# A padded last key tile: 63 of its 65 keys held twice, its value product in two matmuls

## The chip, the core and the metric

The kernel runs on one core of a Trainium2 chip. Its engines are TensorE (PE in the profile, with its weight loads as PEld), VectorE (DVE), ScalarE (ACT), GpSimd (POOL) and SyncE (SP), which issues most transfers. The metric is the device time of one execution in microseconds, the median of several runs.

## The reference

One transformer block: layer norm and self-attention, layer norm and cross-attention on a context of 1601 keys, layer norm and a gated feed-forward. The change touches the cross-attention only.

```python
# B = 8 batches, 256 queries, 1601 context keys, 16 heads of 64, D_MODEL = 128, D_COND = 96
def _attention(x, cond, wq, wk, wv, wo, bo):
    q = (x @ wq).reshape(B, Sq, N_HEADS, D_HEAD)
    k = (cond @ wk).reshape(B, Sk, N_HEADS, D_HEAD)
    v = (cond @ wv).reshape(B, Sk, N_HEADS, D_HEAD)
    attn = jnp.einsum("bqhd,bkhd->bhqk", q, k) * D_HEAD ** (-0.5)
    attn = jax.nn.softmax(attn, axis=-1)
    out = jnp.einsum("bhqk,bkhd->bqhd", attn, v).reshape(B, Sq, N_HEADS * D_HEAD)
    return out @ wo + bo
h = _layernorm(x, g1, b1); x = _attention(h, h, wq1, wk1, wv1, wo1, bo1) + x
h = _layernorm(x, g2, b2); x = _attention(h, ctx_768, wq2, wk2, wv2, wo2, bo2) + x
h = _layernorm(x, g3, b3)
a, gate = jnp.split(h @ w_ff1 + b_ff1, 2, axis=-1)
return a * jax.nn.gelu(gate, approximate=False) @ w_ff2 + b_ff2 + x
```

## The kernel before

The weights are folded, so that a head's scores are a product of 96-wide queries with the raw context, and its value product is one with the raw context too; the output projection comes after. The kernel goes through a short stage for the weights, the self-attention, the cross-attention (by far the longest) and the feed-forward.

**Pairs and tiles.** Two heads of one batch make a pair; their 2 x 256 queries are the 512 columns of a matmul. A batch has 8 pairs, the cross stage 64. The 1601 keys lie in 13 tiles: twelve of 128 keys and a last one, tile 12, of 65 (`CLAST`). `pairs` writes out batches 0 and 7 and puts batches 1 to 6 in a hardware loop of three passes with two batches each, so there are two jumps back to the loop's head.

**High and low parts.** Each float32 operand is held as a rounded high part and the rest as a low part, and a product is three matmuls: high x high, high x low, low x high. In `scores` (L1305 to L1307) the weights are the context `ct_hi`, `ct_lo` with keys as output rows. In `values`, through the helper `three` (L1088 to L1090), the weights are the context with keys as rows, `cn_hi` and `cn_lo`; what moves are the exponentials `p_hi` and `p_lo`; all 39 matmuls of a pair add into one PSUM bank. Column 96 of `cn_hi` holds ones, so that the same product gives the softmax's denominator.

**One step of a pair.** In step t, PE does the scores of the tile three steps on, then what `plan` puts into the step (one or two maxima matmuls L1278 for the pair two on, the queries of that pair, the outputs L1238 of the pair before), and then the values of tile t. ACT takes two exponentials of each score tile, `p_32` (L691) and `p_hi` (L692), two steps ahead of the values. DVE makes `p_lo` (L956) one step ahead of them and reduces the maxima (L937). After tile 12, ACT copies the value bank (L609, `u_sb`), which frees it for the next pair.

**SP's queue.** SP works through one list per pair: in the first pair of a batch it loads the next batch's context (`load_context`, L439 and L440); then it waits for the negated maxima of the pair two on and issues four small transfers (L456) that put them into row 96 of `q_hi`.

**The context's parts.** In the sixth pair of a batch (`needs_prep`) PE transposes the next batch's context in the last four steps (L1103), ACT and DVE split it, and DVE writes one more column for the padded key count (L790). In the same pair POOL splits the untransposed context in `split_context`: one instruction over the twelve full tiles and one over tile 12 for each of `cn_hi` (L509) and `cn_lo` (L513). `vlo_done` counts two per batch.

Of the kernel before, what the change touches and what calls it, by code (L numbers as in the profile page):

```python
# [40 lines left out]
P = 128  # L41
# [36 lines left out]
class Stage:  # L78


    def __init__(self, name, nt, krows, drows, qrows, ahead, nq, mx_groups, mx_per_batch, ring):
        self.name = name
        self.nt = nt
        self.krows = krows
        self.drows = drows
# [36 lines left out]
def build(nc, x, ctx, w, out):  # L122
# [10 lines left out]
    SELF = Stage("self", QT, [P] * QT, P, P, 4, 4, 2, 0, [0, 1, 2, 0, 1, 2, 0, 1])  # L133
    CROSS = Stage("cross", CT, [P] * (CT - 1) + [sh.CLAST], DC + 1, DC, 2, 4, 16, 4,
# [3 lines left out]
    with ExitStack() as stack:  # L138
# [6 lines left out]
        def sem(name):  # L145
# [35 lines left out]
        cn_lo = sb("cn_lo", [P, 2, CT, DC + 2], F32R)  # L181
        q_hi = sb("q_hi", [P, 4, W], F32R)
# [44 lines left out]
                             "b_made", "b_copied"))  # L227
        wff_ready, wff_hi, wff_lo = sem("wff_ready"), sem("wff_hi"), sem("wff_lo")
        LN = ("var_ready", "rstd_made", "stat_step", "row_step", "z_made", "zt_ready")
        S = {}  # L230
        for st in STAGES:
            S[st.name] = {n: sem(f"{st.name}_{n}") for n in (
                "scores_ready", "exp_done", "plo_done", "pv_done", "q_ready", "qhi_done", "qlo_done",
                "mx_ready", "mx_read", "quarter_ready", "negm_ready", "u_copied", "out_ready", "rden_made",
                "out_read", "half_added", "pair_added", "batch_added", "zhi_done", "zlo_done", "chi_done", "vhi_done",
                "vlo_done") + LN}
# [154 lines left out]

        def width(n):

            return (len(CGROUPS[n]) - 1) * P + (sh.CLAST if n == len(CGROUPS) - 1 else P)
# [40 lines left out]
        def load_context(sp, b):  # L435
            full = (CT - 1) * P
            one = isinstance(b, int)
            src = ctx[b] if one else ctx[bass.ds(b, 1)].rearrange("o s d -> (o s) d")
            sp.dma_start(craw[:, 0:CT - 1, :], src[0:full, :].rearrange("(t p) d -> p t d", p=P)).then_inc(ctx_in, 16)  # L439
            sp.dma_start(craw[0:sh.CLAST, CT - 1, :], src[full:sh.SK, :]).then_inc(ctx_in, 16)  # L440

        def mrows(sp, st):
# [16 lines left out]
            def body(pr, last):  # L459
                if st is CROSS and pr.hp == 0 and not last:  # L460

                    sp.wait_ge(s["vlo_done"], 2 * pr.b + 2)
                    sp.wait_ge(s["mx_ready"], (pr.b + 1) * 4 + pr.b * 128)
                    load_context(sp, pr.b + 1)
                nxt = pr.next(st.ahead, last)
                if nxt:
                    row(nxt)

            for pr in ahead_pairs(st):
                row(pr)  # L470
# [31 lines left out]
        def split_context(pool, b, kp):  # L502
            s = S["cross"]
            pool.wait_ge(ctx_in, (b + 1) * 32)


            for n, (hi, t0, t1) in enumerate(((P, 0, CT - 1), (sh.CLAST, CT - 1, CT))):
                pool.wait_ge(s["vlo_done"], 2 * b + n)
                nc.gpsimd.tensor_tensor(out=cn_hi[0:hi, kp, t0:t1, 0:DC], in0=craw[0:hi, t0:t1, :],  # L509
                                        in1=zeros[0:hi, 0:t1 - t0, 0:1].to_broadcast([hi, t1 - t0, DC]),  # L510
                                        op=ALU.add).then_inc(s["vhi_done"], 1)
                pool.wait_ge(s["vhi_done"], 2 * b + n + 1)
                nc.gpsimd.tensor_tensor(out=cn_lo[0:hi, kp, t0:t1, 0:DC], in0=craw[0:hi, t0:t1, :],  # L513
                                        in1=cn_hi[0:hi, kp, t0:t1, 0:DC].bitcast(F32),
                                        op=ALU.subtract).then_inc(s["vlo_done"], 1)
# [260 lines left out]
        def _(dve):  # L776
            v = nc.vector

            def context_groups(groups, b, kp, banks=mx_ps):

                s = S["cross"]
                for n in groups:
# [5 lines left out]
                    if n == len(CGROUPS) - 1:  # L788

                        i = v.tensor_copy(ct_hi[0:DC, kp, sh.SK:sh.SK + 1], bank[0:DC, width(n) - 1:width(n)])  # L790
# [158 lines left out]
            def attention(st):  # L949
                s = S[st.name]  # L950

                def low_part(pr, t):
                    k, kr = st.slot(pr.hp, t), st.krows[t]
# [129 lines left out]
        def _(pe):  # L1083
# [8 lines left out]
            def context_groups(groups, b, kp, banks=mx_ps):  # L1092

                s = S["cross"]
                for n in groups:
                    if n == 0:
                        pe.wait_ge(ctx_in, (b + 1) * 32)
# [184 lines left out]
            def attention(st):  # L1282
# [197 lines left out]
```

## Time and profile before

| | |
|---|---|
| median of 3 runs | 1914.97 us (1914.57 to 1915.7) |
| the profiled execution | 1914.93 us |
| its span, first to last instruction | 1913.1 us |
| mean granted TensorE clock | 0.994 |
| PE busy | 1875.7 us (98%) |
| DVE busy | 1469.8 us (77%) |
| ACT busy | 1327.5 us (69%) |
| POOL busy | 286.9 us (15%) |
| HBM traffic | 6 GB/s over the span |

Busy time counts an engine's instructions of the program, overlaps once. A matmul's row gives a length of about 0.39 us for 512 columns, but the matmuls are pipelined; what one costs is the distance from its start to the next one's, and the timeline's first column has to be read for that. The 1.8 us between the span and the execution's time lie outside the instructions.

### The profile page before, as it was taken

What the parts mean: (1) busy time and instruction counts of PE and PEld (TensorE: products, weight loads), DVE (VectorE), ACT (ScalarE), POOL (GpSimd) and SP (SyncE); (2) the same over time, 40 slices, a digit from 0 to 9 for tenths busy, and PEclk for the clock granted to TensorE, in tenths of its full rate; (3) what the DMA queues carried; (4) which work ended last, traced back from release to release, by engine and by line L of the source; (5) the groups of instructions that cost most, each with busy time, mean ns of one, the idle gap of its engine ahead of it and who ended that gap; (6) DMA issues with size and microseconds to landing.
All of it is one profiled execution on the core that took longest, in us unless ns stands there. A gap on an engine that the chain in (4) does not pass through costs nothing.

```text
span 1913.1 us, 32400 instructions
## 1 busy us (share of the span) xinstructions
PE 1875.7 (98%) x9436; PEld 1522.3 (80%) x9436; DVE 1469.8 (77%) x2902; ACT 1327.5 (69%) x2783; POOL 286.9 (15%) x327
## 2 busy tenths in 40 slices
PE   7999999899999999999999999999999999999998
PEld 6888888778787777777777778777887878777776
DVE  4777777678878787878787878787878788777764
ACT  3788888666676776676666666766776776776772
POOL 1333333300100010001000100010001011101011
PEclk8999999999999999999999999999999999999999
DMA  4000000010000000000000000000000000000000
GB/s 122 2 2 1 0 0 1 1 30 1 1 5 10 1 1 14 1 1 1 15 1 1 2 14 1 1 1 15 1 1 1 14 1 1 1 1 1 1 1 22
DMA packets 97006, 14.17 MB, mean 7 GB/s; under 512 B 88976, under 2 KB 96016, under 8 KB 96848
## 3 DMA queue, kind: packets, MB, share of 16 engines
q1 hardware_dynamic: 94240, 11.90, 4.2%
q8 instruction: 78, 1.28, 0.3%
q10 hardware_dynamic: 2608, 0.34, 0.1%
q14 instruction: 80, 0.66, 0.1%
HBM read 10.89 MB, written 1.05 MB: 6 GB/s over the span
## 4 chain that ended last, share of the span: by engine, by line
PE 94%; DVE 3%; issue 1%; DMA 1%; ACT 1%; SPq 0%; DVEq 0%; POOL 0%; ACTq 0%
PE bank L1088 13%; PE bank L1089 13%; PE bank L1090 13%; PE bank L1305 11%; PE bank L1306 11%; PE bank L1307 11%; PE bank L1278 10%; PE bank L1238 6%; PE bank L1274 2%; DVE mxp L937 1%; DVE p_lo L956 1%; PE bank L1103 1%; PE bank L1450 1%; PE bank L1123 0%; DMA q_hi<-negm 0%
## 5 line engine op out<-in xcount | busy, mean ns | idle before, releaser
L691 ACT ACTIVATE p<-bank 128x512 f32<-128x512 f32 (+1 forms) x960 | 581.3, 606 | 304.6 <-PE bank L1307 304.1
L937 DVE TENSOR_REDUCE mxp<-bank 128x1 f32<-128x400 f32 (+1 forms) x1024 | 559.0, 570 | 191.2 <-PE bank L1278 171.8
L956 DVE TENSOR_TENSOR p_lo<-p,p_hi 128x512 fp32r<-128x512 f32 (+1 forms) x960 | 688.2, 717 | 22.4 <-ACT p_hi L692 15.4
L692 ACT ACTIVATE p_hi<-bank 128x512 fp32r<-128x512 f32 (+1 forms) x960 | 580.5, 605 | 0.0
L1088 PE MATMUL bank<-p_hi,cn_hi 128*97 128x512 f32 (+1 forms) x832 | 338.1, 406 | 0.8 <-DVE p_lo L956 0.8
L1305 PE MATMUL bank<-q_hi,ct_hi 97*128 97x512 f32 (+1 forms) x832 | 331.9, 399 | 5.4 <-ACT p_hi L692 4.5
L1306 PE MATMUL bank<-q_lo,ct_hi 96*128 96x512 f32 (+1 forms) x832 | 331.8, 399 | 0.0
L1307 PE MATMUL bank<-q_hi,ct_lo 96*128 96x512 f32 (+1 forms) x832 | 330.1, 397 | 0.0
L1090 PE MATMUL bank<-p_hi,cn_lo 128*97 128x512 f32 (+1 forms) x832 | 328.1, 394 | 0.0
L1089 PE MATMUL bank<-p_lo,cn_hi 128*97 128x512 f32 (+1 forms) x832 | 327.9, 394 | 0.0
L1278 PE MATMUL bank<-ct_hi,q_hi 96*128 96x400 f32 (+1 forms) x1024 | 311.6, 349 | 5.8 <-DVE mxp L937 5.1
L561 POOL TENSOR_TENSOR o_sum<-o_sb,o_sum 128x256 f32<-128x256 f32 x112 | 85.9, 767 | 1194.1 <-ACT o_sb L658 1194.1
L1278 PEld LDWEIGHTS bank<-ct_hi,q_hi 96*128 96x128 f32 x1024 | 192.5, 188 | 63.8 <-DVE mxp L937 14.8
L1305 PEld LDWEIGHTS bank<-q_hi,ct_hi 97*128 97x128 f32 (+1 forms) x832 | 153.4, 184 | 64.7 <-ACT p_hi L692 5.4
L1307 PEld LDWEIGHTS bank<-q_hi,ct_lo 96*128 96x128 f32 (+1 forms) x832 | 155.6, 187 | 41.1
L1306 PEld LDWEIGHTS bank<-q_lo,ct_hi 96*128 96x128 f32 (+1 forms) x832 | 155.4, 187 | 40.0
L1090 PEld LDWEIGHTS bank<-p_hi,cn_lo 128*97 128x97 f32 (+1 forms) x832 | 134.9, 162 | 58.0
L658 ACT ACTIVATE o_sb<-bank,rden 128x128 f32<-128x128 f32 x512 | 146.0, 372 | 34.4 <-DVE rden L890 34.2
L921 DVE TENSOR_TENSOR q_lo<-bank,q_hi 128x512 fp32r<-128x512 f32 (+1 forms) x128 | 88.2, 689 | 102.2 <-ACT q_hi L609 101.9
L1088 PEld LDWEIGHTS bank<-p_hi,cn_hi 128*97 128x97 f32 (+1 forms) x832 | 135.9, 163 | 21.6 <-DVE p_lo L956 1.3
L1089 PEld LDWEIGHTS bank<-p_lo,cn_hi 128*97 128x97 f32 (+1 forms) x832 | 136.8, 164 | 15.4
L609 ACT ACTIVATE u_sb<-bank 128x512 f32<-128x512 f32 (+1 forms) x128 | 78.9, 617 | 98.2 <-PE bank L1090 98.2
(113 smaller groups left out, 1949.1 us busy)
## 6 DMA issues: line engine op xcount, KB each, us to landing
q_hi<-negm SPq DMA_DIRECT2D x512, 0.5 KB, 2.0
craw<-in_ctx SPq DMA_DIRECT2D x8, 576.0 KB
raw<-in_L_xattn_wq SPq DMA_DIRECT2D x2, 512.0 KB, 4.9
wo<-in_L_xattn_wo SPq DMA_DIRECT2D x2, 512.0 KB, 9.0
out<-xs SPq DMA_DIRECT2D x4, 256.0 KB, 2.3
xs<-in_x SPq DMA_DIRECT2D x1, 896.0 KB, 16.1
raw<-in_L_xattn_wk SPq DMA_DIRECT2D x1, 512.0 KB, 6.5
raw<-in_L_xattn_wv SPq DMA_DIRECT2D x1, 512.0 KB, 7.9
```

Of the source, the lines that this page charges most:

```text
L658: i = nc.scalar.activation(o_sb[:, hh, j, :], bank[:, j * (D + 2):j * (D + 2) + D], ACT.Copy, scale=rden[:, QT * hh + j:QT * hh + j + 1])
L691: nc.scalar.activation(p_32[0:kr, k, :], s_ps[bank][0:kr, :], ACT.Exp, scale=SCALE)
L692: nc.scalar.activation(p_hi[0:kr, k, :], s_ps[bank][0:kr, :], ACT.Exp, scale=SCALE).then_inc(s["exp_done"], 1)
L937: v.tensor_reduce(mxp[:, k, n // 4, n % 4:n % 4 + 1], mx[n % len(mx)][:, 0:MXW[n % 4]], AX.X, ALU.max).then_inc(s["mx_read"], 1)
L956: v.tensor_tensor(out=p_lo[0:kr, k, :], in0=p_32[0:kr, k, :], in1=p_hi[0:kr, k, :].bitcast(F32), op=ALU.subtract).then_inc(s["plo_done"], 1)
L1088: mm(dst, k_hi, m_hi, start=first, stop=False)
L1089: mm(dst, k_hi, m_lo, start=False, stop=False)
L1090: return mm(dst, k_lo, m_hi, start=False, stop=last)
L1278: ins = mm(mx[n % len(mx)][:, 0:xw], q_hi[0:DC, k, c:c + P], ct_hi[0:DC, kp, x0:x0 + xw], start=True, stop=True)
L1305: mm(dst, kh, q_hi[0:r, k, :], start=True, stop=False)
L1306: mm(dst, kh[0:st.qrows], q_lo[0:st.qrows, k, :], start=False, stop=False)
L1307: mm(dst, kl, q_hi[0:st.qrows, k, :], start=False, stop=True).then_inc(s["scores_ready"], 1)
```

## The change

Tile 12 becomes a full tile of 128 rows. Rows 0 to 64 hold the 65 keys; rows 65 to 127 hold the first 63 of them (`TWICE`) once more. The context load gets a third transfer for those rows. Scores, exponentials and the transposed context of tile 12 are then 128 rows wide; `p_lo` is still made on 65 rows (`lrows`).

After the split, `load_end` has SP move three pieces inside SBUF once per batch: the high part of the 65 keys into a new tile `cn_end`, the low part of the last two keys (`LEFT`) behind it, and the low part of the 63 doubled keys over rows 65 to 127 of `cn_hi`. The first value matmul of tile 12 then gives high x high for 65 keys and low x high for 63 in one pass over 128 rows. The second takes `cn_end` on 67 rows against `p_lo`, whose rows 65 and 66 SP has filled with the last two rows of `p_hi`, one transfer of 2 rows x 2 KB per pair: high x low for 65 keys and low x high for the last two. PE waits for that transfer (`prow_in`) between the two.

On POOL, the split is one instruction for each part over all 13 tiles; DVE's extra column (L790) goes.

```diff
-    CROSS = Stage("cross", CT, [P] * (CT - 1) + [sh.CLAST], DC + 1, DC, 2, 4, 16, 4,
+    CROSS = Stage("cross", CT, [P] * CT, sh.CLAST, DC + 1, DC, 2, 4, 16, 4,
...
             sp.dma_start(craw[0:sh.CLAST, CT - 1, :], src[full:sh.SK, :]).then_inc(ctx_in, 16)
+            sp.dma_start(craw[sh.CLAST:P, CT - 1, :], src[full:full + TWICE, :]).then_inc(ctx_in, 16)
+
+        def load_end(sp, b, kp):
+
+            sp.wait_ge(S["cross"]["vlo_done"], b + 1)
+            high, low, end = (t.bitcast(F32) for t in (cn_hi[:, kp, CT - 1, :], cn_lo[:, kp, CT - 1, :], cn_end[:, kp, :]))
+            sp.dma_start(end[0:sh.CLAST], high[0:sh.CLAST]).then_inc(end_in, 16)
+            sp.dma_start(end[sh.CLAST:sh.CLAST + LEFT], low[TWICE:sh.CLAST]).then_inc(end_in, 16)
+            sp.dma_start(high[sh.CLAST:P], low[sh.CLAST:P]).then_inc(end_in, 16)
...
+                if st is CROSS:
+                    if pr.hp == NP_ - 1 and not last:
+                        load_end(sp, pr.b + 1, (pr.bs + 1) % 2)
+                    k = st.slot(pr.hp, CT - 1)
+                    sp.wait_ge(s["exp_done"], (pr.g + 1) * CT)
+                    sp.dma_start(p_lo[sh.CLAST:sh.CLAST + LEFT, k, :].bitcast(F32),
+                                 p_hi[TWICE:sh.CLAST, k, :].bitcast(F32)).then_inc(s["prow_in"], 16)
                 nxt = pr.next(st.ahead, last)
                 if nxt:
                     row(nxt)
...
+            nc.gpsimd.tensor_tensor(out=cn_hi[:, kp, :, 0:DC], in0=craw[:],
+                                    in1=zeros[:, :, 0:1].to_broadcast([P, CT, DC]), op=ALU.add).then_inc(s["vhi_done"], 1)
+            pool.wait_ge(s["vhi_done"], b + 1)
+            nc.gpsimd.tensor_tensor(out=cn_lo[:, kp, :, 0:DC], in0=craw[:], in1=cn_hi[:, kp, :, 0:DC].bitcast(F32),
+                                    op=ALU.subtract).then_inc(s["vlo_done"], 1)
...
-                    if n == len(CGROUPS) - 1:
-
-                        i = v.tensor_copy(ct_hi[0:DC, kp, sh.SK:sh.SK + 1], bank[0:DC, width(n) - 1:width(n)])
...
                     pe.wait_ge(s["plo_done"], pr.g * st.nt + t + 1)
+                    if st is CROSS and t == CT - 1:
+                        if pr.hp == 0:
+                            pe.wait_ge(end_in, 48 * (pr.b + 1))
+                        mm(dst, cn_hi[:, kp, t, 0:DC + 1], p_hi[:, k, :], start=False, stop=False)
+                        pe.wait_ge(s["prow_in"], 16 * (pr.g + 1))
+                        n = sh.CLAST + LEFT
+                        mm(dst, cn_end[0:n, kp, 0:DC + 1], p_lo[0:n, k, :], start=False, stop=True).then_inc(s["pv_done"], 1)
+                        return
```

What stands in PE's list at the end of a pair, before (scores of the tile three on, maxima, values of tile 12, then the next pair's first step):

```order
L1305 MATMUL bank<-q_hi,ct_hi 128x512
L1306 MATMUL bank<-q_lo,ct_hi 128x512
L1307 MATMUL bank<-q_hi,ct_lo 128x512
L1278 MATMUL bank<-ct_hi,q_hi 128x402
L1088 MATMUL bank<-p_hi,cn_hi 97x512
L1089 MATMUL bank<-p_lo,cn_hi 97x512
L1090 MATMUL bank<-p_hi,cn_lo 97x512
```

and the same place in the changed kernel (L1321 to L1323 are the scores there, L1294 the maxima):

```order
L1321 MATMUL bank<-q_hi,ct_hi 128x512
L1322 MATMUL bank<-q_lo,ct_hi 128x512
L1323 MATMUL bank<-q_hi,ct_lo 128x512
L1294 MATMUL bank<-ct_hi,q_hi 128x402
L1337 MATMUL bank<-p_hi,cn_hi 97x512
L1340 MATMUL bank<-p_lo,cn_end 97x512
```

One value matmul of three is gone, the rest stands as it was.

SP's list before, from the feed-forward's weights to the head of the loop, that is batch 0 (the last row but one is the 32 transfers of its eight pairs):

```order
L478 DMA raw<-in_L_xattn_w_ff 128x1024
L479 DMA w<-in_L_xattn_w_ff 128x4x128
L439 DMA craw<-in_ctx 128x12x96
L440 DMA craw<-in_ctx 65x96
L456 DMA q_hi<-negm 1x128x1 x32
L254 UNCONDITIONAL_BRANCH
```

and the end of the same batch in the changed kernel, its seventh and eighth pair (L471 is L456 of before):

```order
L485 DMA p_lo<-p_hi 2x512
L471 DMA q_hi<-negm 1x128x1 x4
L453 DMA cn_end<-cn_hi 65x98
L454 DMA cn_end<-cn_lo 2x98
L455 DMA cn_hi<-cn_lo 63x98
L485 DMA p_lo<-p_hi 2x512
L471 DMA q_hi<-negm 1x128x1 x4
L257 UNCONDITIONAL_BRANCH
```

Each pair has one more transfer ahead of its four, and the eighth pair of a batch three more ahead of that.

## Rows read from the trace of the kernel before

**Rows 1.** The page: busy times, and the chain that ended last

```profile
PE 1875.7 (98%) x9436; PEld 1522.3 (80%) x9436; DVE 1469.8 (77%) x2902; ACT 1327.5 (69%) x2783; POOL 286.9 (15%) x327
...
PE 94%; DVE 3%; issue 1%; DMA 1%; ACT 1%; SPq 0%; DVEq 0%; POOL 0%; ACTq 0%
```

**Rows 2.** Busy by stretch, one pair: us, then each engine, clock, DMA

```profile
708.45:731.22 22.77, 22.77 (x109) 18.18 (x108) 17.42 (x34) 15.98 (x33) 1.48 (x2) 1.00 0.00 1
```

**Rows 3.** Timeline, tile 12 of one pair: start, us, engine, line, instruction

```profile
724.05 0.39 PE L1306 MATMUL bank<-q_lo,ct_hi 96*65 96x512 f32 x1
...
724.28 0.39 PE L1307 MATMUL bank<-q_hi,ct_lo 96*65 96x512 f32 x1
...
725.21 0.58 ACT L692 ACTIVATE p_hi<-bank 65x512 fp32r<-65x512 f32 x1
...
730.07 0.39 PE L1089 MATMUL bank<-p_lo,cn_hi 65*97 65x512 f32 x1
...
730.30 0.39 PE L1090 MATMUL bank<-p_hi,cn_lo 65*97 65x512 f32 x1
...
730.53 0.39 PE L1305 MATMUL bank<-q_hi,ct_hi 97*128 97x512 f32 x1
...
730.73 0.60 ACT L609 ACTIVATE u_sb<-bank 97x512 f32<-97x512 f32 x1 [1.49 <-PE bank L1090]
730.76 0.39 PE L1306 MATMUL bank<-q_lo,ct_hi 96*128 96x512 f32 x1
...
730.94 0.17 DVE L947 TENSOR_REDUCE negm<-mxp 128x4 fp32r<-128x16 f32 x1
...
731.14 0.47 SPq L456 DMA_DIRECT2D q_hi<-negm  x1
```

**Rows 4.** The transfers of L456, all 512: from issue to landing

```profile
DMA to landing us min/median/max: 1.9/2.0/3.5
```

**Rows 5.** Groups by form, 400 to 1800 us: busy us, mean ns

```profile
L1103 PE MATMUL bank<-ident,craw 128*96 128x128 f32 x84 | 12.6, 272 | 0.0
...
L1103 PE MATMUL bank<-ident,craw 65*96 65x65 f32 x7 | 1.5, 221 | 0.0
```

**Rows 6.** Timeline, tile 12 in the sixth pair of a batch

```profile
703.06 0.59 ACT L692 ACTIVATE p_hi<-bank 65x512 fp32r<-65x512 f32 x1
...
707.28 0.40 PE L1089 MATMUL bank<-p_lo,cn_hi 65*97 65x512 f32 x1
```

**Rows 7.** Timeline, POOL's split earlier in that pair

```profile
691.01 2.56 POOL L509 TENSOR_TENSOR cn_hi<-craw,zeros 128x1152 fp32r<-128x1152 f32 x1
...
692.82 1.30 DVE L956 TENSOR_TENSOR p_lo<-p,p_hi 128x512 fp32r<-128x512 f32 x1
...
693.65 2.80 POOL L513 TENSOR_TENSOR cn_lo<-craw,cn_hi 128x1152 fp32r<-128x1152 f32 x1
...
695.01 1.99 DVE L956 TENSOR_TENSOR p_lo<-p,p_hi 128x512 fp32r<-128x512 f32 x1
...
696.53 0.68 POOL L509 TENSOR_TENSOR cn_hi<-craw,zeros 65x96 fp32r<-65x96 f32 x1
...
697.54 0.93 PE L1278 MATMUL bank<-ct_hi,q_hi 96*128 96x402 f32 x2 [0.55 <-DVE mxp L937]
```

**Rows 8.** Timeline, tile 12 of the last pair

```profile
1856.95 0.58 ACT L692 ACTIVATE p_hi<-bank 65x512 fp32r<-65x512 f32 x1
...
1859.66 0.39 PE L1089 MATMUL bank<-p_lo,cn_hi 65*97 65x512 f32 x1
```

**Rows 9.** Timeline, PE behind the loop's second jump back

```profile
1313.84 0.49 PE L1305 MATMUL bank<-q_hi,ct_hi 97*128 97x512 f32 x1 [2.25 <-ACT p_hi L692]
...
1315.35 0.63 PE L1088 MATMUL bank<-p_hi,cn_hi 128*97 128x512 f32 x1
...
1315.78 0.63 PE L1089 MATMUL bank<-p_lo,cn_hi 128*97 128x512 f32 x1
```

**Rows 10.** Busy by stretch there; the clock is the third number from the end

```profile
1315.00:1318.50 3.50, 3.50 (x13) 2.77 (x12) 1.85 (x3) 1.84 (x4) 0.00 (x0) 0.54 0.59 148
```

More of the change, by code:

```diff
@@ L78, with __init__ @@
 class Stage:
-    def __init__(self, name, nt, krows, drows, qrows, ahead, nq, mx_groups, mx_per_batch, ring):
+    def __init__(self, name, nt, krows, last_rows, drows, qrows, ahead, nq, mx_groups, mx_per_batch, ring):
         self.name = name
@@ L84, in __init__ @@
         self.krows = krows
+        self.lrows = [P] * (nt - 1) + [last_rows]
         self.drows = drows
@@ L181, in build @@
         cn_lo = sb("cn_lo", [P, 2, CT, DC + 2], F32R)
+        cn_end = sb("cn_end", [P, 2, DC + 2], F32R)
         q_hi = sb("q_hi", [P, 4, W], F32R)
@@ L227, in build @@
                              "b_made", "b_copied"))
+        end_in = sem("end_in")
         wff_ready, wff_hi, wff_lo = sem("wff_ready"), sem("wff_hi"), sem("wff_lo")
@@ L235, in build @@
                 "out_read", "half_added", "pair_added", "batch_added", "zhi_done", "zlo_done", "chi_done", "vhi_done",
-                "vlo_done") + LN}
+                "vlo_done", "prow_in") + LN}
         for st in STAGES:
@@ L390, in dve_count @@
             return fill + 1 - act_count(fill)
+        TWICE = P - sh.CLAST
+        LEFT = sh.CLAST - TWICE
         def width(n):
-            return (len(CGROUPS[n]) - 1) * P + (sh.CLAST if n == len(CGROUPS) - 1 else P)
+            return len(CGROUPS[n]) * P
         def heads(t, half, odd, c):
@@ L467, in body @@
                     row(nxt)
+            if st is CROSS:
+                load_end(sp, 0, 0)
             for pr in ahead_pairs(st):
@@ L503, in split_context @@
             s = S["cross"]
[L504 to L515, printed above, removed]
+            pool.wait_ge(ctx_in, (b + 1) * 48)
+            pool.wait_ge(s["vlo_done"], b)
+            nc.gpsimd.tensor_tensor(out=cn_hi[:, kp, :, 0:DC], in0=craw[:],
[3 more added lines that the diff above has]
+                                    op=ALU.subtract).then_inc(s["vlo_done"], 1)
         @block.gpsimd
@@ L952, in low_part @@
                 def low_part(pr, t):
-                    k, kr = st.slot(pr.hp, t), st.krows[t]
+                    k, kr = st.slot(pr.hp, t), st.lrows[t]
                     dve.wait_ge(s["exp_done"], pr.g * st.nt + t + 1)
@@ L1096, in context_groups @@
                     if n == 0:
-                        pe.wait_ge(ctx_in, (b + 1) * 32)
+                        pe.wait_ge(ctx_in, (b + 1) * 48)
                     fill = b * (16 * NP_ + 4) + n
@@ L1310, in values @@
                     kp, k, kr = pr.bs % 2, st.slot(pr.hp, t), st.krows[t]
+                    dst = u_ps[0:st.drows, :]
                     if t == 0:
```

6 lines of the change are left out of this document (3 added, 3 removed).

## The prediction

> **What bounds the kernel now.** The page comes first: PE is busy 98% of the span, and the chain that ended last lies on PE for 94% [rows 1]. Those are averages, so the second view is one pair of the cross stage by itself: in the 22.77 us from 708.45, PE is busy for all of them, DVE for 17.42 and ACT for 15.98 [rows 2]. So in a usual pair PE sets the pace, and DVE, the next, would have 5.35 us to spare. The third view is the timeline, and its first column: a value matmul of tile 12 starts 0.23 us after the one before (730.07, 730.30, 730.53), although each row says 0.39 [rows 3]. What PE saves is therefore counted in starts, 0.23 us each. There are 8 batches x 8 pairs = 64 pairs.
>
> **The matmul that goes.** One of three value matmuls per pair: 64 x 0.23 = 14.7 us less on PE. It pays in full only where PE has no wait behind it that stands still. Behind tile 12 PE goes on with scores that are ready, and the copy of the value bank on ACT starts when the last value matmul ends (730.30 + 0.39 = 730.69, copy at 730.73 [rows 3]); it moves forward with it, and so does all that ACT queues behind it. I find no wait at that place that would keep its old time.
>
> **The rows that get wider.** The scores of tile 12 have 128 instead of 65 weight columns. Starts with 65 columns are 0.23 us apart (724.05, 724.28), with 128 also 0.23 (730.53, 730.76) [rows 3]: nothing. The value product over 128 instead of 65 rows moves the same 512 columns: nothing. ACT works on 128 partitions at once, 0.58 us for 65 of them; it has 6.8 us to spare per pair [rows 2, 3]. The last transpose of a batch grows from a 65-row form (221 ns) to the full one (272 ns) [rows 5]: 8 x 0.05 = 0.4 us. DVE's dropped column copy is off the path.
>
> **The two rows by transfer.** SP waits for the exponentials of tile 12, issues, and PE needs the rows at its second value matmul. `p_hi` ends at 725.21 + 0.58 = 725.79, and the second matmul starts at 730.07 [rows 3]: 4.28 us. How quickly SP reacts shows in its present transfers: the negated maxima end at 731.11 and the issue stands at 731.14 [rows 3]; landing takes 1.9 to 3.5 us, median 2.0 [rows 4]. The trace has no transfer of 2 rows x 2 KB, so the price is bounded by these: 1.9 us below, 3.5 us above, and with 0.03 us ahead both fit into 4.28. I take 2.0, as the present ones also go from SBUF to SBUF and are small. In the sixth pair of a batch there are 707.28 - 703.65 = 3.63 us [rows 6], still above 3.53. In the last pair there are 1859.66 - 1857.53 = 2.13 us [rows 8]: 2.03 fits, 3.53 would cost 1.4 us once. I put 0 into the sum and keep 0 to 1.4.
>
> What is queued behind SP's new wait: the four transfers with the maxima of the pair two on. They are needed only when that pair's scores begin, in the eleventh step of the next pair, more than half a pair later; in a usual pair their source is made at 730.94, 5 us after the new wait ends [rows 3], so they don't move at all. In the sixth pair the maxima are ready earlier and these transfers now go after the new one; they still have a pair to land. `load_end` comes at the head of the eighth pair, for a product more than a pair later. The context load is issued at the head of a batch's first pair, 10 steps ahead of that pair's new transfer. Each costs the end nothing. PE's added wait is one that has been met, like the wait for `p_lo` ahead of every first value matmul, which shows no gap.
>
> **POOL's longer instructions.** This is the one place where I expect something back. In the sixth pair POOL's L509 runs from 691.01 to 693.57, and DVE's `p_lo`, begun at 692.82, takes 1.30 us and ends at 694.12, 0.55 after POOL. L513 runs from 693.65 to 696.45; the next `p_lo`, begun at 695.01, takes 1.99 us and ends at 697.00, again 0.55 after POOL. PE then waits 0.55 us for the maxima behind it, at 697.54 [rows 7]. So the end of L513 sets when `p_lo` comes, and through the reduction behind it when PE goes on. The Trainium skill, page "SBUF — State Buffer", section "SBUF: two separate sides", has the rule: GpSimd and a VectorE instruction with two SBUF inputs share a port pair that is locked for a whole instruction, and the other blocks. By that rule, the trace agrees, with 0.55 us after POOL's end both times.
>
> Two instructions over twelve tiles become two over thirteen. By tiles, 2.56/12 + 2.80/12 = 0.21 + 0.23 = 0.45 us more until L513 ends. The short pieces that go came after it (696.53 [rows 7]) and held nobody whom PE waited for. So `p_lo`, the maxima and PE come 0.45 us later, since PE already waits there: the split for batches 1 to 7 stands in 7 sixth pairs of the cross stage, 7 x 0.45 = 3.1 us. Below, it could be 0, if PE's wait has another origin; above, twice as much (6.3 us), if the later end catches one more DVE instruction in each. I take 3.1.
>
> **The sum.** -14.7 + 0.4 + 0 + 3.1 = -11.2 us. The span goes from 1913.1 to 1901.9 and the profiled execution from 1914.93 to 1903.7. The median of the runs before is 1914.97, 0.04 above that execution, so the same number stands for the median.
>
> **A thing that doesn't depend on the change.** At the loop's second jump back PE paused 2.25 us [rows 9]; soon after, its granted clock was 0.54 of full over 3.5 us [rows 10], the lower of its two levels (1.2 instead of 2.4 GHz) for most of it, and starts were 0.43 apart instead of 0.23 [rows 9]. Seven such steps and a shorter one cost about 1.5 us. The first jump has the same pause at full clock. Other times of the same pauses may give none or two of these: 1.5 us either way, in the range alone.
>
> **The rivals.** (a) POOL's share is missing: PE's wait in the sixth pair is not set by L513's end. Then -14.7 + 0.4 = -14.3, 1900.6 us. For it: the added piece is only a twelfth, and DVE might come to it at another moment after the pair has shortened. Against it: the same 0.55 twice.
> (b) The transfer comes too late, and the time is over that of before. The place is the second value matmul of tile 12. The price starts once landing takes more than 4.25 us in 56 usual pairs (3.60 in the seven sixth ones). At 5.0 us: 56 x 0.75 + 7 x 1.4 + some 3 in the last = 55 us, less 11.2: 1959 us. It decides for slower from about 4.5 us. Against it: none of 512 transfers took over 3.5 us [rows 4]. For it: none of them moved 2 KB per row.
> (c) The edit gives nothing, since another engine takes over as the bound: PE's share only becomes waiting, 1914.9 us or with POOL's part 1918. Against it: DVE would have to find 5 us in a pair [rows 2].
>
> **How the numbers follow.** The forecast has 0.62, (a) 0.28, (b) 0.03, (c) 0.04, something in between that moves the time less than 0.03. Low end: (a) and no low-clock stretch, 1900.6 - 1.5 = 1899.1. High end: the forecast with a second such stretch (+1.5), the last pair's 1.4 and some of POOL's upper bound (+1.2 of 3.2): 1907.8. A measurement of this kernel can tell about 0.2%, 3.8 us, from no change. The forecast and (a) are faster by 0.6% and 0.75%: 0.93 with part of the rest; (c) gives 0.04 for the same; slower 0.03 from (b).
>
> **What would show it.** In the profile after: 64 fewer L1089-like rows, 9372 matmuls for 9436; a usual pair of 22.54 us; no idle time of PE released by the transfer into `p_lo`, whose landing stands near 2.0 us; POOL's two split instructions at 2.8 and 3.0 us, the blocked `p_lo` some 0.2 us and then 0.2 us more behind, and PE's wait for the maxima in the sixth pair at about 1.0 instead of 0.55. I am wrong if PE waits at L1340 in usual pairs, if a usual pair shortens by clearly less than 0.23 us, or if the sixth pairs shorten as much as the others.

## The result, and the profile after

The median went from 1915.34 us (four runs on the same chip, 1914.57 to 1919.13) to 1897.96 us (four runs, 1896.78 to 1904.83), a ratio of 0.9907 with a 95% interval from 0.9879 to 0.9935. In a later series on another chip the same kernel had 1898.71 us against 1918.15, ratio 0.9902 (0.9885 to 0.9918). The change gives some 17 us; the first interval reaches from 12.4 to 23.2 us. The prediction said 11.2, which is just outside it, and a range from 1899.1 to 1907.8; the time lies 1.1 us under that range.

The page after, busy times and chain, to be read beside [rows 1]:

```profile
PE 1863.8 (98%) x9372; PEld 1526.5 (80%) x9372; DVE 1473.0 (77%) x2894; ACT 1327.4 (70%) x2783; POOL 281.9 (15%) x311
...
PE 94%; DVE 3%; issue 2%; DMA 1%; ACT 0%; SPq 0%; DVEq 0%; POOL 0%; ACTq 0%
...
p_lo<-p_hi SPq DMA_DIRECT2D x64, 4.0 KB
```

There are 64 fewer matmuls, 9372 as expected, and PE is still the bound. The busy shares tell no more than that; the pair does. Busy by stretch over one pair, with the columns of [rows 2]:

```profile
712.90:735.40 22.50, 22.50 (x109) 18.24 (x108) 17.94 (x34) 16.02 (x34) 1.47 (x2) 1.00 0.03 3
```

PE has no hole in it. The timeline around tile 12 of a pair, beside [rows 3]:

```profile
728.65 0.40 PE L1337 MATMUL bank<-p_hi,cn_hi 128*97 128x512 f32 x1
...
746.52 0.59 ACT L711 ACTIVATE p_hi<-bank 128x512 fp32r<-128x512 f32 x1
...
747.14 0.64 SPq L485 DMA_DIRECT2D p_lo<-p_hi  x1
...
751.11 0.40 PE L1337 MATMUL bank<-p_hi,cn_hi 128*97 128x512 f32 x1
...
751.35 0.40 PE L1340 MATMUL bank<-p_lo,cn_end 67*97 67x512 f32 x1
...
751.58 0.40 PE L1321 MATMUL bank<-q_hi,ct_hi 97*128 97x512 f32 x1
...
751.86 0.60 ACT L628 ACTIVATE u_sb<-bank 97x512 f32<-97x512 f32 x1 [1.33 <-PE bank L1340]
```

`p_hi` ends at 747.11, SP issues at 747.14, and the second value matmul starts at 751.35, 0.24 us after the first and with no wait of its own: the transfer has 4.24 us and is hidden. But from one L1337 to the next, 728.65 to 751.11, a pair takes 22.46 us. The prediction wanted 22.54.

To compare kernels I use one number from here on: the mean length of a usual pair, from the start of ACT's copy of the value bank to that of the next pair's, over 27 pairs at full clock (the second to fifth pairs of the batches), and the same over the seven sixth pairs. Between two executions of the changed kernel it repeats to 0.001 us in usual pairs and 0.006 in sixth ones; times of whole runs don't come near that.

| | usual pair | sixth pair |
|---|---|---|
| before | 22.766 us | 25.795 us |
| after | 22.465 us | 25.893 us |
| difference | -0.301 us | +0.098 us |

57 x 0.301 less and 7 x 0.098 more make 16.5 us, nearly all of the 17.4 between the medians. So the surplus isn't some event at an edge of the program. It sits in every pair: 0.30 us where one matmul in tile 12 was to give 0.23.

The sixth pair of a batch, timeline, beside [rows 7]:

```profile
689.75 2.73 POOL L530 TENSOR_TENSOR cn_hi<-craw,zeros 128x1248 fp32r<-128x1248 f32 x1
...
691.56 1.47 DVE L972 TENSOR_TENSOR p_lo<-p,p_hi 128x512 fp32r<-128x512 f32 x1
...
692.56 3.00 POOL L533 TENSOR_TENSOR cn_lo<-craw,cn_hi 128x1248 fp32r<-128x1248 f32 x1
...
693.92 2.19 DVE L972 TENSOR_TENSOR p_lo<-p,p_hi 128x512 fp32r<-128x512 f32 x1
...
696.64 0.93 PE L1294 MATMUL bank<-ct_hi,q_hi 96*128 96x402 f32 x2 [0.75 <-DVE mxp L953]
```

POOL's instructions are 0.17 and 0.20 us longer, 2.73 and 3.00 where 2.8 and 3.0 were expected. Each blocked `p_lo` again ends 0.55 us after them (692.48 and 693.03; 695.56 and 696.11), and PE's wait for the maxima grew from 0.55 to 0.75, not to the 1.0 that the prediction wanted to see. The rest of the delay comes earlier: counted from the copy of the value bank that opens the pair, PE's maxima matmul of the step before already starts 0.17 us later than in the kernel further down that has the shorter instructions (13.13 against 12.96 us), which is what the first POOL instruction grew by. So POOL delays PE at two places, as the same chain predicts, and in all a little less than 0.45.

The last pair, timeline, beside [rows 8]:

```profile
1847.28 0.59 ACT L711 ACTIVATE p_hi<-bank 128x512 fp32r<-128x512 f32 x1
...
1847.90 0.62 SPq L485 DMA_DIRECT2D p_lo<-p_hi  x1
...
1850.04 0.39 PE L1340 MATMUL bank<-p_lo,cn_end 67*97 67x512 f32 x1
```

There too no wait stands at L1340, 2.14 us after the issue.

One part of the profiled execution must not be put down to the change. That execution took 1904.83 us; the other three took 1896.78 to 1898.55. Busy by stretch behind the first and the second jump back of the loop, clock third from the end, beside [rows 10]:

```profile
936.00:944.00 8.00, 6.58 (x20) 5.25 (x21) 2.56 (x5) 3.68 (x8) 0.00 (x0) 0.57 0.37 84
...
1308.00:1316.00 8.00, 6.90 (x20) 5.49 (x21) 2.88 (x5) 3.77 (x8) 0.00 (x0) 0.57 0.36 84
```

Behind both jumps the granted clock was at its lower level (1.2 of 2.4 GHz) for most of 8 us; before, it was for about 3.5 us behind the second alone. The same kernel, executed in the later series, in the same stretches:

```profile
936.00:944.00 8.00, 8.00 (x38) 6.53 (x37) 5.49 (x11) 5.63 (x14) 1.47 (x2) 0.89 0.32 81
...
1308.00:1316.00 8.00, 8.00 (x41) 6.62 (x40) 6.60 (x13) 5.86 (x13) 1.47 (x2) 1.00 0.18 51
```

That execution took 1898.29 us with a span of 1896.5, against 1903.0 for the first. The usual pairs are equal in both. What differs is the low clock: added up over the whole execution it was granted for 40.0 us in the first and for 22.1 in the second. The 17.9 us between them are worth at most 9 us of full clock, so they can make the 6.5. The time of a single execution is therefore not used below to tell two kernels apart.

### The profile page after: what moved, and what is told of

Read it like the earlier page. It is cut to its first block, busy times and chain, and to the rows that moved or that the text cites. A ratio compares the mean times of both kernels' runs of the same rounds, so it can differ in the third digit from the quotient of the medians.

```text
span 1903.0 us, 32403 instructions
## 1 busy us (share of the span) xinstructions
PE 1863.8 (98%) x9372; PEld 1526.5 (80%) x9372; DVE 1473.0 (77%) x2894; ACT 1327.4 (70%) x2783; POOL 281.9 (15%) x311
## 4 chain that ended last, share of the span: by engine, by line
PE 94%; DVE 3%; issue 2%; DMA 1%; ACT 0%; SPq 0%; DVEq 0%; POOL 0%; ACTq 0%
PE bank L1104 13%; PE bank L1106 12%; PE bank L1105 12%; PE bank L1321 12%; PE bank L1322 11%; PE bank L1323 11%; PE bank L1294 10%; PE bank L1254 6%; PE bank L1290 2%; DVE mxp L953 1%; PE bank L1337 1%; PE bank L1340 1%; DVE p_lo L972 1%; PE bank L1119 1%; PE bank L1475 1%
## 5 line engine op out<-in xcount | busy, mean ns | idle before, releaser
L710 ACT ACTIVATE p<-bank 128x512 f32<-128x512 f32 x960 | 581.3, 606 | 304.9 <-PE bank L1323 304.5
L972 DVE TENSOR_TENSOR p_lo<-p,p_hi 128x512 fp32r<-128x512 f32 (+1 forms) x960 | 691.2, 720 | 22.1 <-ACT p_hi L711 14.9
L711 ACT ACTIVATE p_hi<-bank 128x512 fp32r<-128x512 f32 x960 | 581.5, 606 | 0.0
L1321 PE MATMUL bank<-q_hi,ct_hi 97*128 97x512 f32 x832 | 332.5, 400 | 5.7 <-ACT p_hi L711 2.5
L1322 PE MATMUL bank<-q_lo,ct_hi 96*128 96x512 f32 x832 | 330.4, 397 | 0.0
L1323 PE MATMUL bank<-q_hi,ct_lo 96*128 96x512 f32 x832 | 329.2, 396 | 0.0
L1294 PE MATMUL bank<-ct_hi,q_hi 96*128 96x400 f32 (+1 forms) x1024 | 312.6, 350 | 7.0 <-DVE mxp L953 6.3
L1104 PE MATMUL bank<-p_hi,cn_hi 128*97 128x512 f32 x768 | 312.5, 407 | 0.9 <-DVE p_lo L972 0.9
L1106 PE MATMUL bank<-p_hi,cn_lo 128*97 128x512 f32 x768 | 303.6, 395 | 0.0
L1105 PE MATMUL bank<-p_lo,cn_hi 128*97 128x512 f32 x768 | 302.9, 394 | 0.0
L1294 PEld LDWEIGHTS bank<-ct_hi,q_hi 96*128 96x128 f32 x1024 | 192.4, 188 | 61.1 <-DVE mxp L953 17.3
L1321 PEld LDWEIGHTS bank<-q_hi,ct_hi 97*128 97x128 f32 x832 | 157.4, 189 | 64.9 <-ACT p_hi L711 2.9
L1323 PEld LDWEIGHTS bank<-q_hi,ct_lo 96*128 96x128 f32 x832 | 159.4, 192 | 37.4
L1322 PEld LDWEIGHTS bank<-q_lo,ct_hi 96*128 96x128 f32 x832 | 159.3, 191 | 37.2
```

What stands on the lines that cost most here:

```text
L710: nc.scalar.activation(p_32[0:kr, k, :], s_ps[bank][0:kr, :], ACT.Exp, scale=SCALE)
L711: nc.scalar.activation(p_hi[0:kr, k, :], s_ps[bank][0:kr, :], ACT.Exp, scale=SCALE).then_inc(s["exp_done"], 1)
L1104: mm(dst, k_hi, m_hi, start=first, stop=False)
L1105: mm(dst, k_hi, m_lo, start=False, stop=False)
L1106: return mm(dst, k_lo, m_hi, start=False, stop=last)
L1294: ins = mm(mx[n % len(mx)][:, 0:xw], q_hi[0:DC, k, c:c + P], ct_hi[0:DC, kp, x0:x0 + xw], start=True, stop=True)
```

## The experiments

The question was what gives 0.30 us per pair in place of 0.23. Theory T1: the matmul alone gives all of it, its true price being larger than the distance of two starts. Theory T2: the change has moved tiles. `cn_end` (784 bytes per partition, 800 with rounding) is allocated between `cn_lo` and `q_hi`, so that `q_hi`, `q_lo`, `p_32`, `p_hi`, `p_lo` and all behind them lie 800 bytes further on, while the context tiles keep their place; the remaining matmuls then start closer together. The first four kernels were timed on one chip against a before of 1916.17 us.

**The unused tile alone.** The kernel before, with the new tile at its new place and nothing that uses it:

```diff
         cn_lo = sb("cn_lo", [P, 2, CT, DC + 2], F32R)
+        cn_end = sb("cn_end", [P, 2, DC + 2], F32R)
         q_hi = sb("q_hi", [P, 4, W], F32R)
```

> The kernel before with the new tile cn_end (2 x 98 x 4 = 784 bytes per partition) allocated at its place behind cn_lo and never used, so that all tiles behind it (q_hi, q_lo, the exponentials) move by 784 bytes. In the changed kernel a usual pair went from 22.77 to 22.47 us, 0.30 instead of the 0.23 of one matmul; the other score matmuls L1306 and L1307 start 2.5 ns closer together there. Theory A (the addresses of the moving operands do it): a usual pair of 22.70 us here, 64 x 0.07 = 4.5 us less in all, about 1910.5. Rival B (the shorter end of the pair changes how PE meets ACT and DVE): 22.77 us, as before, about 1915. The low-clock stretches come and go by some us in either.

Measured: 1910.51 us, ratio 0.9972 (0.9961 to 0.9984); usual pair 22.683, sixth 25.745. The instructions are the same as before to the last one, and the pair is 0.083 us shorter. Timeline of this kernel, the first value matmul of tile 12 in two pairs that follow each other:

```profile
818.86 0.39 PE L1089 MATMUL bank<-p_hi,cn_hi 65*97 65x512 f32 x1
...
841.57 0.39 PE L1089 MATMUL bank<-p_hi,cn_hi 65*97 65x512 f32 x1
```

and of the kernel before:

```profile
820.91 0.39 PE L1088 MATMUL bank<-p_hi,cn_hi 65*97 65x512 f32 x1
...
843.69 0.39 PE L1088 MATMUL bank<-p_hi,cn_hi 65*97 65x512 f32 x1
```

22.71 against 22.78 for these two.

**The changed kernel with its tile out of the way.** `cn_end` is allocated last, behind all others:

```diff
         cn_lo = sb("cn_lo", [P, 2, CT, DC + 2], F32R)
-        cn_end = sb("cn_end", [P, 2, DC + 2], F32R)
...
         w2 = sb("w2", [P, FC, D])
+        cn_end = sb("cn_end", [P, 2, DC + 2], F32R)
```

> The changed kernel with cn_end allocated behind the last tile, so that every other tile has the address it had in the kernel before. Theory A (addresses): a usual pair of 22.54 us instead of 22.47, about 1902. Rival B (the meeting of the engines): 22.47 us, about 1897.5, as the changed kernel.

Measured: 1905.30 us, ratio 0.9939 (0.9923 to 0.9956); usual pair 22.558, sixth 25.937. The same work, at the old places, gains 10.9 us. That is almost the 11.2 of the prediction's sum, which had left the places out. Timeline of this kernel, the first value matmul of tile 12 in two pairs that follow each other:

```profile
816.16 0.39 PE L1337 MATMUL bank<-p_hi,cn_hi 128*97 128x512 f32 x1
...
838.70 0.39 PE L1337 MATMUL bank<-p_hi,cn_hi 128*97 128x512 f32 x1
```

**One matmul alone.** The kernel before without its third value matmul of tile 12; it leaves out the low parts of those 65 keys, and has no transfer, no wait and no wider row:

```diff
+                    if st is CROSS and t == CT - 1:
+                        mm(u_ps[0:st.drows, :], vh, p_hi[0:kr, k, :], start=False, stop=False)
+                        mm(u_ps[0:st.drows, :], vh, p_lo[0:kr, k, :], start=False, stop=True).then_inc(s["pv_done"], 1)
+                        return
                     three(u_ps[0:st.drows, :], vh, vl, p_hi[0:kr, k, :], p_lo[0:kr, k, :],
```

> The kernel before without the third value matmul of tile 12 (low part of the 65 values x high part of the exponentials is left out), and nothing else: no transfer, no wider rows, no new tile, addresses as before. Theory A (one matmul is 0.23, the rest of the gain is addresses): a usual pair of 22.54 us, sixth pair 25.5, in all 64 x 0.23 = 14.7 us less, about 1900.4. Rival B (the shorter end does all of it): a usual pair of 22.47 us, 19.2 us less, about 1896.

Measured: 1902.99 us, ratio 0.9932 (0.9912 to 0.9951); usual pair 22.558, sixth 25.598. The same two places in its timeline:

```profile
815.96 0.39 PE L1322 MATMUL bank<-p_hi,cn_hi 65*97 65x512 f32 x1
...
838.53 0.39 PE L1322 MATMUL bank<-p_hi,cn_hi 65*97 65x512 f32 x1
```

Taking one matmul away makes the pair 0.208 us shorter, in this kernel and in the one before it alike, not 0.30. T1 falls; T2 stands. The two effects add to within 0.01 us: -0.083 (places, in the kernel before) or -0.093 (22.558 to 22.465, in the changed one), and -0.208.

The missing 0.02 is not in the matmul that went. In the kernel before, its start is 0.230 us ahead of the next one, over the 27 pairs, as the prediction read it. But the others don't keep their distances: without it, the first score matmul of each of the twelve full tiles is followed after 236.6 ns instead of 235.1, which alone makes 0.018 us per pair. And 0.208 is a mean. Batches use the two halves of the double-buffered tiles in turn; by half, this kernel gains 0.219 and 0.193 us per pair, and the one with the tile at the end 0.186 and 0.233. That both means are the same to 0.001 us is in part luck.

Where the 0.09 lies, the groups by form show, matmuls of a second score product between 570 and 680 us (busy us, mean ns). Before:

```profile
L1306 PE MATMUL bank<-q_lo,ct_hi 96*128 96x512 f32 x58 | 23.1, 398 | 0.0
```

After:

```profile
L1322 PE MATMUL bank<-q_lo,ct_hi 96*128 96x512 f32 x64 | 25.3, 395 | 0.0
```

The unused tile alone:

```profile
L1307 PE MATMUL bank<-q_lo,ct_hi 96*128 96x512 f32 x58 | 22.9, 396 | 0.0
```

The new tile at the end:

```profile
L1322 PE MATMUL bank<-q_lo,ct_hi 96*128 96x512 f32 x63 | 25.1, 399 | 0.0
```

395 and 396 ns with the tile in front of the queries, 398 and 399 without. By starts, over the 27 pairs, it is the same: from each of the three score matmuls of a tile to the next instruction's start the mean is 235.3, 236.1 and 233.8 ns before, 234.6, 233.2 and 231.9 with the unused tile, and 234.9, 233.0 and 231.5 after. A pair has 13 of each. With the unused tile these 39 matmuls give 0.07 of the 0.083 us, nearly all of it in the second and the third of a tile. The value matmuls hardly take part.

**POOL's split in two pieces again.** The changed kernel with the split of before, twelve tiles and then one (`vlo_done` counts two per batch again, and the waits on it with it):

```diff
-            nc.gpsimd.tensor_tensor(out=cn_hi[:, kp, :, 0:DC], in0=craw[:],
...
+            for n, (t0, t1) in enumerate(((0, CT - 1), (CT - 1, CT))):
+                pool.wait_ge(s["vlo_done"], 2 * b + n)
+                nc.gpsimd.tensor_tensor(out=cn_hi[:, kp, t0:t1, 0:DC], in0=craw[:, t0:t1, :],
...
+                nc.gpsimd.tensor_tensor(out=cn_lo[:, kp, t0:t1, 0:DC], in0=craw[:, t0:t1, :], in1=cn_hi[:, kp, t0:t1, 0:DC].bitcast(F32),
```

> The changed kernel with POOL's split cut in two again, twelve tiles and then tile 12 (now 128 rows), four instructions as before. Theory (the longer second instruction holds VectorE's p_lo and so PE in the sixth pair of a batch): the sixth pair, 25.8 us in the changed kernel, goes to 25.4 (25.73 before less the 0.3 of a usual pair), seven times, 2.6 us less in all. Rival (the sixth pair's own transposes and copies of the wider tile 12 cost it): it stays at 25.8 us.

Measured: 1898.37 us, ratio 0.9911 (0.9894 to 0.9928); usual pair 22.465, sixth 25.538. Timeline of its sixth pair:

```profile
685.81 2.56 POOL L531 TENSOR_TENSOR cn_hi<-craw,zeros 128x1152 fp32r<-128x1152 f32 x1
...
687.62 1.30 DVE L975 TENSOR_TENSOR p_lo<-p,p_hi 128x512 fp32r<-128x512 f32 x1
...
688.45 2.78 POOL L535 TENSOR_TENSOR cn_lo<-craw,cn_hi 128x1152 fp32r<-128x1152 f32 x1
...
689.81 1.97 DVE L975 TENSOR_TENSOR p_lo<-p,p_hi 128x512 fp32r<-128x512 f32 x1
...
692.33 0.93 PE L1297 MATMUL bank<-ct_hi,q_hi 96*128 96x402 f32 x2 [0.53 <-DVE mxp L956]
```

The durations of before are back, `p_lo` ends 0.55 and 0.55 us after POOL (688.37 and 688.92; 691.23 and 691.78), and PE's wait is 0.53 again. The longer instructions cost 25.893 - 25.538 = 0.355 us in each of seven pairs, 2.5 us in all. In the median of whole runs this doesn't show, so the kernel was timed again beside the changed kernel on one chip.

> The changed kernel with POOL's split in two pieces again, in more rounds. By the sixth pairs of its trace, 25.53 against 25.90 us seven times, it should be 2.6 us quicker than the changed kernel on the same chip, 0.990 of before against 0.991; rival: the time that PE gets back there is lost again in the steps behind, and both are the same.

> The changed kernel itself once more, beside the next one on one chip: a usual pair of 22.46 us, about 0.991 of before, 1898. The low-clock stretches behind the loop's jumps and between the stages come and go: a single execution between 1895 and 1905.

Measured: 1898.87 us (1897.57 to 1902.28) with the split in pieces, sixth pair 25.536; 1898.71 us (1896.71 to 1901.10) for the changed kernel, sixth pair 25.899. The pair's gain repeats, the medians are equal, and the 2.6 us that were expected of them are missing. In the four executions of the kernel in pieces the mean clock was 0.992 or 0.993, in those of the changed kernel 0.993 to 0.995. In the two that were profiled the clock was low for 32.5 and 22.1 us, and behind the first jump PE paused 3.74 us against 2.65. That this took back what the pairs gave is argued, not shown; why the clock was lower isn't known. No kernel here was shown to be faster than the changed one.

**Which places matter.** The next kernels are the kernel before with an unused tile of 32, 64 or 800 bytes per partition at one place:

| kernel | bytes, place | median or time, us | before, same chip | usual pair |
|---|---|---|---|---|
| unused `cn_end` (above) | 800, before `q_hi` | 1910.51 | 1916.17 | 22.683 |
| `e5` | 800, `q_lo` to `p_32` | 1910.27 | 1912.81 | 22.688 |
| `e6` | 32, before `q_hi` | 1911.52 | 1912.81 | 22.683 |
| `e9` | 64, before `q_hi` | 1913.04 | 1918.15 | 22.714 |
| `e13` | 32, `p_32` to `p_hi` | 1908.34 | 1915.75 | 22.688 |
| `e14` | 32, `p_hi` to `p_lo` | 1909.74 | 1915.75 | 22.721 |
| `e10` | 32, behind `p_lo` | 1918.65 | 1918.15 | 22.762 |
| `e15` | 32, before all tiles | 1917.72 | 1915.75 | 22.766 |

The kernels of this table from `e5` on were executed once each; such times can't tell 0.3% apart, and what is read is the pair's length. Their edits, one line each:

```diff
         q_lo = sb("q_lo", [P, 4, W], F32R)
+        pad = sb("pad", [P, 200])                # e5
...
         cn_lo = sb("cn_lo", [P, 2, CT, DC + 2], F32R)
+        pad = sb("pad", [P, 8])                  # e6, and [P, 16] in e9
...
         p_32 = sb("p_32", [P, NPS, W])
+        pad = sb("pad", [P, 8])                  # e13
...
         p_hi = sb("p_hi", [P, NPS, W], F32R)
+        pad = sb("pad", [P, 8])                  # e14
...
         p_lo = sb("p_lo", [P, NPS, W], F32R)
+        pad = sb("pad", [P, 8])                  # e10
...
+        pad = sb("pad", [P, 8])                  # e15
         xs = sb("xs", [P, NSLAB, D])
```

> The kernel before with 800 unused bytes per partition behind q_lo, so that q_hi and q_lo stay at 159808 and 168000 and only p_32, p_hi, p_lo and what follows move by the 800 bytes by which the changed kernel moves them. If the place of the queries (what moves through the score matmuls) makes the score matmuls quicker: a usual pair of 22.77 us, as before. If the place of the exponentials does, which ACT writes while PE runs: 22.67 us, as with the pad in front of the queries.

The queries stay where they were and the exponentials move, and the pair is as short as with both moved.

> The kernel before with only 32 unused bytes per partition in front of q_hi. The changed kernel's q_hi stands at 160608, 32 bytes off a multiple of 64, that of before at 159808, a multiple of 64. If it is the place within 64 bytes that counts: a usual pair of 22.67 us. If it is the larger shift: 22.77 us.

32 bytes do what 800 do, to a thousandth of a microsecond. 800 is 12 x 64 + 32, which suggests that only the rest within 64 bytes counts.

> The kernel before with 64 unused bytes per partition in front of q_hi, which keeps every tile at the place within 64 bytes that it had. 32 bytes gave a usual pair of 22.67 us, 800 bytes (12.5 x 64) gave 22.67 too. If the place within 64 bytes does it: 22.77 us here. If any shift against the context tiles does it: 22.67 us.

That was too simple: 64 bytes should have done nothing by it, and give 0.052 us of the 0.083. So the rest within 64 bytes isn't all that counts.

> The kernel before with 32 unused bytes per partition behind p_lo: queries and exponentials stay where they were, only the maxima, u_sb and what follows move. If the exponentials' own place does it (a pad between queries and exponentials gave 22.69 us): 22.77 us here. If the place of the small tiles behind them does it: 22.67 us.

The small tiles behind `p_lo` and the weights of the other stages don't matter: 22.762 against 22.766.

> The kernel before with 32 unused bytes per partition between p_32 and p_hi: p_hi, p_lo and what follows move, queries and p_32 stay. If p_hi or p_lo, which ACT and DVE write and PE reads, decide: a usual pair of 22.67 to 22.69 us. If p_32 does (written by ACT, read by DVE, never by PE): 22.77 us.

> The kernel before with 32 unused bytes per partition between p_hi and p_lo: only p_lo and what follows move. If p_lo decides: 22.67 to 22.69 us. If p_hi or p_32: 22.77 us. With something between, several tiles share in it.

Moving `p_hi` and `p_lo` alone gives nearly the whole effect (22.688 against 22.683). Moving `p_lo` alone gives something over a half of it, in an odd form: its pairs take 22.69 us in the batches that use one half of the double-buffered tiles (the context and the queries' source `zt`) and 22.76 in the others. The halves differ in nothing but their place. Other kernels show the same split, smaller: 22.763 and 22.768 before, 22.665 and 22.706 with the unused `cn_end`. So the place of the exponentials against the double-buffered tiles counts.

> The kernel before with 32 unused bytes per partition in front of the first tile, so that every tile moves alike. If the place of a tile within 64 bytes counts by itself: 22.67 us, as with 32 bytes in front of the queries. If what counts is how queries and exponentials lie against the context tiles and each other: 22.77 us.

With every tile moved by the same 32 bytes the pair is 22.766 us, as before to the third digit. Timeline of this kernel, the first value matmul of tile 12 in two pairs that follow each other:

```profile
819.95 0.39 PE L1089 MATMUL bank<-p_hi,cn_hi 65*97 65x512 f32 x1
...
842.72 0.39 PE L1089 MATMUL bank<-p_hi,cn_hi 65*97 65x512 f32 x1
```

So, as far as a shift by 32 bytes can tell, it isn't a tile's own address that counts but the distances between tiles. By what mechanism they change the spacing of matmuls stays open: no view of the profile shows a matmul's reads one by one.

**How long the small transfer takes.** In the changed kernel the landing is hidden, so it can only be said to be under 2.14 us. To see it, SP was made to wait for the exponentials of two more tiles before it issues:

```diff
-                    sp.wait_ge(s["exp_done"], (pr.g + 1) * CT)
+                    sp.wait_ge(s["exp_done"], (pr.g + 1) * CT + (0 if last and pr.hp == NP_ - 1 else 2))
```

> The changed kernel with the small transfer held back until two more tiles' exponentials are done (the last pair apart), which moves its issue from 4.28 us ahead of the second value matmul to 0.84 us ahead of it. Theory (the transfer lands about 2.0 us after its issue and is hidden by 2.2 us in the changed kernel): PE now waits 1.2 us at L1340 in every usual pair, a pair of 23.6 to 23.7 us, about 1970 us in all. If the transfer were quicker than any seen (0.8 us): no wait and no change. If it takes 3.5 us: 2.7 us per pair, about 2065.

Measured: 1981.38 us; usual pair 23.504, sixth 27.825. Timeline:

```profile
765.47 0.64 SPq L485 DMA_DIRECT2D p_lo<-p_hi  x1
...
766.03 0.40 PE L1337 MATMUL bank<-p_hi,cn_hi 128*97 128x512 f32 x1
...
767.25 0.16 PEld L1340 LDWEIGHTS bank<-p_lo,cn_end 67*97 67x97 f32 x1 [1.24 <-DMA p_lo<-p_hi]
767.25 0.47 PE L1340 MATMUL bank<-p_lo,cn_end 67*97 67x512 f32 x1 [0.82 <-DMA p_lo<-p_hi]
```

From issue to use it takes 767.25 - 765.47 = 1.78 us, and between 1.77 and 1.86 in all 63 pairs in which PE now waits for it. A usual pair is 1.04 us longer, 23.50 us where 23.6 to 23.7 was expected. This is what rival (b) would have looked like. The total is over what 63 such waits make (65.5 us), since the sixth and seventh pairs of a batch lost more. The sixth ones lost 1.9 us each. Of the seven seventh pairs two took 23.5 us, and five, those of batches 1 to 5, about 25.0: each of these five ran into a stretch at the lower clock that the changed kernel doesn't have there (0.72 over the 6 us from 718, 0.59 over the 4 us from 914). 65.5 + 7 x 0.9 + 5 x 1.5 = 79 us, against 76.6 between the spans of the two profiled executions, so this is the whole of it but for what the loop's jumps and the batches' first pairs moved.

**Without the transfer.** The changed kernel without the two rows, its second matmul on 65 rows; it leaves out the low parts of the last two keys:

```diff
-                    sp.wait_ge(s["exp_done"], (pr.g + 1) * CT)
-                    sp.dma_start(p_lo[sh.CLAST:sh.CLAST + LEFT, k, :].bitcast(F32),
-                                 p_hi[TWICE:sh.CLAST, k, :].bitcast(F32)).then_inc(s["prow_in"], 16)
...
-                        pe.wait_ge(s["prow_in"], 16 * (pr.g + 1))
-                        n = sh.CLAST + LEFT
+                        n = sh.CLAST
```

> The changed kernel without the small transfer per pair and without PE's wait for it; the second value matmul takes 65 rows, so the low part of the last two keys' values is left out. Theory (the transfer and the wait cost nothing): a usual pair of 22.46 us and a last pair as in the changed kernel, 18.07 us from tile 12 to tile 12. Rival (waiting in mid tile costs PE a gap even when it is met): 22.3 to 22.4 us.

Measured: 1895.94 us in one execution, usual pair 22.465, sixth 25.892, last pair 18.09 against 18.07. Timeline:

```profile
747.01 0.40 PE L1336 MATMUL bank<-p_lo,cn_end 65*97 65x512 f32 x1
...
769.49 0.39 PE L1336 MATMUL bank<-p_lo,cn_end 65*97 65x512 f32 x1
```

The transfer, SP's wait and PE's wait cost nothing that a pair shows, to 0.001 us. The whole time is within the spread of the changed kernel's own runs; this execution happened to have no low clock behind the jumps.

## Why the prediction was right in its sign and missed in its size

| the prediction's step | its term, us | measured, us |
|---|---|---|
| the matmul that goes | 64 x 0.23 = -14.7 | 64 x 0.208 = -13.3 (0.230 for itself, 0.022 back in the rest) |
| the rows that get wider, transposes among them | +0.4 | 0 |
| the two rows by transfer, PE's wait | 0 | 0 |
| POOL's longer instructions | 7 x 0.45 = +3.1 | 7 x 0.355 = +2.5 |
| where the tiles lie | none | 64 x 0.09 = -6 |
| sum | -11.2 | about -17 (medians: -17.4) |

**What bounds the kernel.** Right: PE set the pace before and does after, without a hole in a usual pair, and rival (c) is out.

**The matmul that goes.** The mechanism held: it comes off the path in every pair and nothing behind it kept its old time. "What PE saves is therefore counted in starts, 0.23 us each" read the matmul's own distance rightly, 0.230 us. It left out that the remaining matmuls could change theirs when one goes; they took back 0.022 us, so that a pair is 0.208 shorter. 1.4 us too much gain.

**The step that failed** is "The rows that get wider" with what it took as granted, that the rest of the pair costs what it did. It compared starts that are given to a hundredth of a microsecond, found 0.23 for both widths and put the spacing of all other matmuls at no change; it priced the instructions of the diff and no others. The diff also has a line that allocates `cn_end` among the tiles, and by the unused tile alone this gives 0.083 us per pair, by the move of `cn_end` to the end 0.093. This term, 5.3 us by the one and 6.0 by the other, is about the whole distance between the forecast gain and the measured one (6.2 us). With the tile allocated last, the changed kernel gained 10.9 us, close to the 11.2 of the other terms. That they were so close taken together is partly luck: the matmul was put 1.4 us too high, the wider rows and POOL's part 1.0 us too dear. The prediction's own sign for being wrong was a usual pair that shortens by less than 0.23; it had none for one that shortens by more, and its range allowed for none.

**Wider rows.** Starts were not further apart, as said. With the split in pieces a sixth pair takes 25.538 us, and 25.795 less 0.208 for the matmul (and 0.05 for the places, 25.745 against 25.795) is 25.537: the wider transposes and copies come to nothing that shows, not to 0.05 each.

**The two rows by transfer.** Right. Landing was put at 2.0 us between 1.9 and 3.5 and was 1.78, below even the lower bound, which cost the prediction nothing. In the last pair 2.14 us were enough, so the 0 to 1.4 kept for it was 0. The price of a late landing is real: moved two tiles on, it costs a usual pair 1.04 us.

**POOL's longer instructions.** Right in the chain: 0.55 us after POOL's end, four times more in the rows shown of the changed kernel and of the one with the split in pieces, and at all fourteen such instructions of the changed kernel's cross stage. This agrees with the rule of the Trainium skill, page "SBUF — State Buffer", section "SBUF: two separate sides", that the blocked instruction stands for the whole of the other's. The place was only half of it, since the first instruction already delays PE by its 0.17 us, one step ahead of the wait that the prediction watched. The size, by tiles, was 0.45; a thirteenth tile adds 0.17 + 0.20 = 0.37 to the two durations. Part of an instruction doesn't grow with its tiles, as the 0.68 us for one tile of 65 rows in [rows 7] could have told, and the pair shows 0.355. Rival (a) is out: the share exists. That the median came out nearer to rival (a)'s 1900.6 than to the forecast is by the term of the places.

**The low clock.** 1.5 us either way was too narrow: two executions of the changed kernel lie 6.5 us apart in their spans. It isn't what moved the median: the ratio was 0.9907 and 0.9902 in two series, and the surplus stands in pairs at full clock.

## What to carry to other kernels

When a change allocates or resizes an on-chip tile, build the kernel before with that tile added and unused: it shows how much of a later difference is not the edit's. Measure a saving by the mean length of a repeated unit over many of them: neighbouring rows show what one instruction takes, not what the others do once it is gone, and whole times spread here by more than the terms in question. A small transfer that has twice its landing time ahead of its user, on a queue where nobody waits behind it, was free.

## What was not expected of the hardware

Where unused bytes lie between tiles changes how closely matmuls follow each other: the same instructions took 22.766, 22.714 or 22.683 us per pair, up to 0.36%, with 0, 64 or 32 bytes put before the queries; 22.721 with 32 before `p_lo` alone, where it went by the half of the double-buffered tiles; and again 22.766 with all tiles moved together.

The stretch at the lower clock behind a loop's jump back was 0, some 3.5 or most of 8 us long for much the same pause of PE: in the kernel before 2.26 us with none and 2.25 with 3.5, in the changed kernel 2.49 and 2.38 us with most of 8 each, and 2.65 and 2.62 with 3.5 and none in its later execution. Timeline of the changed kernel's profiled execution behind the first jump:

```profile
934.54 0.39 PE L1340 MATMUL bank<-p_lo,cn_end 67*97 67x512 f32 x1
...
937.42 0.79 PE L1321 MATMUL bank<-q_hi,ct_hi 97*128 97x512 f32 x1 [2.49 <-ACT p_hi L711]
...
940.14 0.63 PE L1104 MATMUL bank<-p_hi,cn_hi 128*97 128x512 f32 x1
```

It went with the execution, not with the kernel: one program had 0.57 behind both jumps in one and 0.89 and 1.00 in another.
